# Rounding the attention's values into their padded places straight from PSUM

### Which function is being tuned?

```python
q = (x @ Wq + bq).reshape(B, T, N_Q, d).transpose(0, 2, 1, 3)
k = (x @ Wk + bk).reshape(B, T, N_KV, d).transpose(0, 2, 1, 3)
v = (x @ Wv + bv).reshape(B, T, N_KV, d).transpose(0, 2, 1, 3)
q = _rope(q)
k = _rope(k)
qg = q.reshape(B, N_KV, g, T, d)
scores = jnp.einsum('bhgnd,bhsd->bhns', qg, k) * (1.0 / jnp.sqrt(jnp.float32(d)))
mask = jnp.tril(jnp.ones((T, T), dtype=bool))
att = jax.nn.softmax(jnp.where(mask, scores, -jnp.inf), axis=-1)
y = jnp.einsum('bhns,bhsd->bhnd', att, v)
```

### Which lines change?

In the first step for each half, VectorE added the bias to the projected values in one operation from PSUM into `v_rows`, which released the bank; four copies then rounded the heads into their padded places, and four subtractions made the low parts. Now four additions, one for each head, write the rounded values from PSUM to their places, and the addition into `v_rows` comes after them and releases the bank. The four subtractions are a function of their own; for the first half they are placed behind the second half's rotation, for the second half directly behind the values. TensorE waits for the new counts.

```diff
--- before.py
+++ after.py
@@ -1734,17 +1734,21 @@
                 slot = ("V", f, 0)
                 tiles = slice(f * ST, (f + 1) * ST)
                 dve.wait_ge(ring_filled, SLOT_NO[slot] + 1)
-                nc.vector.tensor_tensor(v_rows[:, tiles, :], ps_f[SLOT_NO[slot] % NBANKS][:, 0:ST * CKV].rearrange("p (t c) -> p t c", c=CKV),
-                                        w.bv[:, :].unsqueeze(1).to_broadcast([P, ST, CKV]), ALU.add).then_inc(ring_dve, 1)
-                dve.wait_ge(ring_dve, taken_before(slot, False) + 1)
-                at = [(h, h % HP * PART, v_rows[:, tiles, h * DA:(h + 1) * DA]) for h in range(NKV)]
-                for h, c, v in at:
-                    last = nc.vector.tensor_copy(w.vals[:, tiles, h, c:c + DA], v)
-                last.then_inc(vals_step, 1)
-                dve.wait_ge(vals_step, 2 * f + 1)
-                for h, c, v in at:
-                    last = nc.vector.tensor_tensor(w.vals[:, tiles, h, c + LOW:c + LOW + DA], v, w.vals[:, tiles, h, c:c + DA].bitcast(F32),
-                                                   ALU.subtract)
+                src = ps_f[SLOT_NO[slot] % NBANKS][:, 0:ST * CKV].rearrange("p (t c) -> p t c", c=CKV)
+                bias = w.bv[:, :].unsqueeze(1).to_broadcast([P, ST, CKV])
+                for h in range(NKV):
+                    c, mine = h % HP * PART, slice(h * DA, (h + 1) * DA)
+                    nc.vector.tensor_tensor(w.vals[:, tiles, h, c:c + DA], src[:, :, mine], bias[:, :, mine], ALU.add)
+                nc.vector.tensor_tensor(v_rows[:, tiles, :], src, bias, ALU.add).then_inc(ring_dve, 1)
+
+            def low_values(f):
+
+                tiles = slice(f * ST, (f + 1) * ST)
+                dve.wait_ge(ring_dve, taken_before(("V", f, 0), False) + 1)
+                for h in range(NKV):
+                    c = h % HP * PART
+                    last = nc.vector.tensor_tensor(w.vals[:, tiles, h, c + LOW:c + LOW + DA], v_rows[:, tiles, h * DA:(h + 1) * DA],
+                                                   w.vals[:, tiles, h, c:c + DA].bitcast(F32), ALU.subtract)
                 last.then_inc(vals_step, 1)
 
             def maximum(u, n):
@@ -1810,10 +1814,14 @@
                         if (a, b) == (0, 1):
                             layernorm(1, range(ST // 2, ST))
                         rotate(a, b)
+                        if (a, b) == (1, 1):
+                            low_values(0)
                     if (kind, a, b) == ("V", 0, 0):
                         dve.wait_ge(w.ready, w.READY)
                     if kind == "V":
                         values(a)
+                        if a == 1:
+                            low_values(1)
                     if kind == "M":
                         maximum(a, b)
                     if kind == "Y":
@@ -2045,9 +2053,9 @@
                     pe.wait_ge(lows_dve if on_dve else lows_pool, count)
                     parts = [(w.vals[:, j, h, :], part) for part in (probs_hi, probs_lo)]
                 if m == 0:
+                    pe.wait_ge(vals_step, 1)
+                if m == FIRST_OF[2]:
                     pe.wait_ge(vals_step, 2)
-                if m == FIRST_OF[2]:
-                    pe.wait_ge(vals_step, 4)
                 if m == FIRST_OF[u] and u >= 2:
                     pe.wait_ge(sums_taken, u - 1)
                 c = n0 - f * SPAN
```

### What does the profiler show before the change?

The page is one execution under the profiler, slowest core; times in us unless marked ns, Lnnn a source line. Parts: engine busy times, 40 slices in busy tenths (PEclk is TensorE's granted clock), DMA queues, the critical chain, the costliest instruction groups (busy, mean ns, idle before and its releaser), DMA issues.

```text
span 386.4 us, 6499 instructions; the slowest of 8 cores (383.0 to 386.4 us)
## 1 busy us (share of the span) xinstructions
PE 370.7 (96%) x2179; PEld 283.4 (73%) x2179; DVE 272.8 (71%) x653; ACT 220.9 (57%) x486; POOL 200.4 (52%) x204
## 2 busy tenths in 40 slices
PE   7979999999999999999999999999989999999997
PEld 6847877778778878777777677787646677666786
DVE  3884886678769678767867987828774966771942
ACT  1885767376665565764666654533417496781532
POOL 2465475556665466466477676651416666520500
PEclk9988999999999999999999999999989999999999
DMA  7980102017020010000000000180000000000001
GB/s 174 313 214 1 57 0 70 0 34 218 29 68 2 0 54 2 2 2 0 2 0 3 1 1 3 63 232 5 0 0 1 2 3 0 0 2 0 3 0 56
DMA packets 9522, 15.59 MB, mean 40 GB/s; under 512 B 2705, under 2 KB 6418, under 8 KB 9362
## 3 DMA queue, kind: packets, MB, share of 16 engines
q1 hardware_dynamic: 8946, 14.92, 13.6%
q10 hardware_dynamic: 544, 0.26, 0.2%
HBM read 14.65 MB, written 0.52 MB: 39 GB/s over the span
## 4 chain that ended last, share of the span: by engine, by line
PE 78%; DVE 13%; issue 3%; ACT 3%; DMA 1%; POOL 1%; SPq 0%; DVEq 0%; POOLq 0%; ACTq 0%
PE proj L990 15%; PE ps_w L1101 11%; PE ps_o L1062 7%; PE ps_s L1041 7%; PE ps_o L1056 6%; PE ps_u L1075 5%; PE ps_y_c L2055 5%; PE ps_b_c L2032 2%; PE ps_f_c L1970 2%; DVE part_max_c L1754 2%; DVE vals_c L1742 2%; DVE qT L586 1%; DMA x_sb<-in_x 1%; PE bank_b L1401 1%; PE bank_a L1401 1%
## 5 line engine op out<-in xcount | busy, mean ns | idle before, releaser
L915 POOL TENSOR_TENSOR swapped<-swapped,sin_sb 128x512 f32<-128x512 f32 x40 | 53.3, 1335 | 39.5 <-ACT swapped L791 39.5
L939 POOL TENSOR_TENSOR v_dec_lo<-v_dec,v_dec_hi 128x512 fp32r<-128x512 f32 x28 | 36.3, 1295 | 38.2 <-ACT v_dec_hi L826 37.8
L990 PE MATMUL proj<-xnT_hi,wkq_hi 128*128 128x512 f32 x74 | 44.3, 599 | 0.0
L929 POOL TENSOR_TENSOR q_dec<-qT,outer_sb 128x512 f32<-128x512 f32 x28 | 41.1, 1468 | 4.1 <-DVE qT L586 2.5
L790 ACT ACTIVATE swapped<-proj 64x512 f32<-64x512 f32 x37 | 22.0, 595 | 28.1 <-PE proj L990 28.0
L1041 PE MATMUL ps_s<-qT,kT 128*128 128x512 f32 x64 | 34.2, 616 | 2.0 <-DVE qT L586 1.9
L1863 POOL TENSOR_TENSOR probs_lo_c<-probs_c,probs_hi_c 128x512 fp32r<-128x512 f32 (+3 forms) x29 | 27.9, 982 | 15.7 <-ACT probs_hi_c L1906 15.4
L835 ACT ACTIVATE oT_hi<-ps_o 128x512 fp32r<-128x512 f32 x28 | 16.6, 594 | 33.5 <-PE ps_o L1062 33.5
L815 ACT ACTIVATE v_dec<-v_rows,vdecay_sb 128x128 f32<-128x128 f32 x112 | 35.6, 389 | 0.3
L1062 PE MATMUL ps_o<-scores,v_rows 128*128 128x512 f32 x64 | 33.8, 611 | 0.9 <-issue 0.9
L586 DVE TENSOR_TENSOR qT<-qT,swapped 128x512 f32<-128x512 f32 x32 | 32.5, 1035 | 1.4 <-POOL swapped L915 1.4
(11 more groups left out here) (308 smaller groups left out, 970.2 us busy)
## 6 DMA issues: line engine op xcount, KB each, us to landing
raw_wo<-in_wo SPq DMA_DIRECT2D x4, 512.0 KB, 3.7
w<-in_w SPq DMA_DIRECT2D x2, 1024.0 KB
raw_kq<-in_wkq SPq DMA_DIRECT2D x3, 640.0 KB, 4.4
x_sb<-in_x SPq DMA_DIRECT2D x4, 256.0 KB, 5.8
rope_c<-in_a_rope SPq DMA_DIRECT2D x1, 1024.0 KB, 8.2
decay_sb<-in_decay SPq DMA_DIRECT2D x1, 768.0 KB, 11.5
outer_sb<-in_outer SPq DMA_DIRECT2D x1, 768.0 KB, 13.4
sel_in_c<-in_a_sel SPq DMA_DIRECT2D x1, 768.0 KB, 7.1
```

Source lines behind the costliest of these rows:

```text
L915: nc.gpsimd.tensor_tensor(swapped[:, r % NSWAP, :], swapped[:, r % NSWAP, :], sin[:, f * HALF:(f + 1) * HALF], ALU.mult)\
L929: nc.gpsimd.tensor_tensor(q_dec[:, s % 2, :, :], qT[:, f, :, i * P:(i + 1) * P], outer[:, g * GROUP:(g + 1) * GROUP, :], ALU.mult).then_in ...
L939: nc.gpsimd.tensor_tensor(v_dec_lo[:, n % 2, :], v_dec[:, n % 2, :], v_dec_hi[:, n % 2, :].bitcast(F32), ALU.subtract)\
L990: last = nc.tensor.matmul(dst, lhs(k, a), rhs(k, b), start=i == 0, stop=i == len(PRODUCTS) - 1)
```

### How long did it take before?

| | |
|---|---|
| median of 3 runs | 388.99 us (388.94 to 390.12) |
| the profiled execution's own time | 388.78 us |
| its span, slowest core | 386.4 us (cores 383.0 to 386.4) |
| TensorE busy | 370.7 us, 96% of the span |
| VectorE busy | 272.8 us, 71% |
| ScalarE busy | 220.9 us, 57% |
| GpSimd busy | 200.4 us, 52% |

### What happened to the run time?

The edit saved 1.3% of the run time.

The changed kernel takes 383.97 us (median of its runs, the undisturbed ones 383.64 to 384.1) against 388.94 us before (388.19 to 390.12) on the same chip. The ratio is 0.9871 with a 95% interval of 0.9847 to 0.9895, so 1.0 to 1.5% faster. One run of the five, at 428.23 us, had the cores of one die at a granted clock of 0.81 to 0.86; it is not counted.

A forecast was written before the change was run, and what follows sets the result against it. VectorE was taken to set the pace where the change acts, its copies held by GpSimd's operations. Gains of 2.6 + 0.8 + 1.0 less 0.4 made 4.0 us, giving 385.0 us, 8 times in 10 within 383.4 to 387.0.

The forecast's parts named there:

- 2.6 us, that the first maxima start when the first product is there: First half: VectorE free at about 278 with short additions, so row maxima start at about 279.9, not 282.5; 2.6 us gained.
- 1.0 us for the half clock behind TensorE's pause: Behind TensorE's pause ending at 282.8: half clock costs 1.0 of the 2.00 us from 286 to 288, counted as gained.
- 0.4 us lost to the subtractions at their new place: First half's subtractions, now before the second unit's maxima, meet GpSimd's rotation; 0.4 us lost.
- 0.8 us from the second half: Second half's values: copies of 1.48 us give way to about 0.7 us of additions; 0.8 us gained.
- The feared way to a slower kernel: First half: GpSimd holds the new additions too, bank free at about 282, not 277; about 390.2 us; slower by over 0.3%: 0.03.

### Why was the prediction right, and in which step it was not?

Main cause, shown: GpSimd's two bias additions (4.7 us) held VectorE's four small copies between SBUF tiles, so that they took 4.78 us, and the first row maxima, with TensorE's next products, waited behind them. The pause that this made in TensorE's work then brought half clock with it. With these additions cut to 8 of 256 columns and VectorE's code untouched, the copies took 0.56 us and the kernel 384.72 us against 388.52 (the kernel before, timed with this run and with the others below that are set against this number). The change gets the same by a path GpSimd doesn't hold: four additions that read one operand from PSUM took 0.61 us, and those that ran beside GpSimd's additions took as long as the one ahead of them, 0.22 us each. GpSimd's additions still took 4.72 us. The kernel went from 388.94 to 383.97 us (ratio 0.9847 to 0.9895), where 385.0 us had been forecast within 383.4 to 387.0.

The Trainium skill, "GPSIMD Engine Reference", section "1. Specifications", says that GpSimd shares its interfaces to SBUF with VectorE, with contention where a VectorE instruction runs in a mode that uses two ports or has two inputs in SBUF. The runs agree: subtractions with two SBUF inputs took 4.36 against 0.63 us, and additions with one input in PSUM were not slowed. The copies, with their one SBUF input, took 4.78 against 0.56 us; whether they ran in a mode that uses two ports no run shows.

Point by point, with the terms of the forecast sum:

- 2.6 us, that the first maxima start when the first product is there rather than behind the copies. Right: 2.55 us (6.43 against 3.88 us, median of eight cores, measured from the start of VectorE's last operation ahead of the first half's values; the points below are measured from there too). It needs both parts of the change. With rounding from PSUM but the subtractions left in place, these took 4.36 us and the maxima gained 0.57 us; with the subtractions moved but the copies kept, 0.67 us. The kernels took 386.42 and 386.74 us.
- 1.0 us for the half clock behind TensorE's pause. Right in kind, too small: seven idle products put into that pause of the kernel before kept the clock at 1.00, left the copies at 4.79 us, and brought VectorE's next rotation, that of the second half, 1.65 us forward (387.02 us against 388.52). The forecast had counted only the 2 us from 286 to 288, and the granted clock was already at 0.65 in the window from 284 to 286; priced in the same way, both windows make 0.7 + 1.0 = 1.7 us. In the changed kernel 1.38 us more was gained between the first maximum and that rotation. That is 0.27 us less, and the eight maxima took 3.54 us instead of 3.27. With the bias additions cut and VectorE's code untouched they took 3.54 us too, and with late maxima but full clock 3.27, so it comes with the early start and not with the new code. That VectorE then follows TensorE's products one by one is my reading.
- 0.4 us lost to the subtractions at their new place. Right: from the rotation to the second half's values it was 11.09 us instead of 10.59, and without the move it stayed at 10.59 to 10.63. The subtractions took 1.70 us there, beside GpSimd's rotation of 1.33 us, but most of it was off the path.
- 0.8 us from the second half, "copies of 1.48 us give way to about 0.7 us of additions". The step that failed. The amount came out, 0.90 us, but not from there, so that its size is right was luck. With the second half's copies put back in the changed kernel it took 383.87 us against 383.97, and the same time to the third unit's maxima. With only the subtractions moved and all copies kept, the stretch from values to maxima was already 2.44 us instead of 3.35: the second half's copies and subtractions took 1.12 and 0.63 us instead of 1.48 and 1.45. The forecast had left the second half's subtractions out. By the timelines, moving the first half's subtractions shifted the second half's values against GpSimd's operations, so that its subtractions fell into a pause of GpSimd; no run moved GpSimd's operations alone. What is saved beyond that only turns into a wait of VectorE for TensorE's product, 0.73 us in the changed kernel. Rounding from PSUM with the subtractions left in place also gives 2.45 us: either measure gives this term, and both together give it once.

The measured terms, 2.55 + 1.38 - 0.50 + 0.90, make 4.33 us, and that is also what the eight cores' median shows at the end of the span: nothing was given back later. The timed fall is 4.97 us with an interval of 4.1 to 6.0 (388.94 times 1.05% and 1.53%). The 0.6 us between the two wasn't traced to a cause. 4.33 us lies within that interval, cores reach the attention up to 3.3 us apart in the kernel before, and the changed kernel with the second half's copies put back, which keeps the same 4.3 us in the attention, fell by 4.37 us (383.87 against 388.24 us).

The feared way to a slower kernel, additions held as well and the PSUM bank freed late, did not occur: the bank was taken at 277.8 us, beside GpSimd's work. Its price, 390.2 us, had been given without a sum, and no run shows it.

### What carries over to other kernels?

When a small VectorE operation takes several times what others of its size take, look at what GpSimd does in the same microseconds. If its end coincides with the end of a GpSimd operation, read one input from PSUM while the bank is still held, or move the VectorE operation, and check that the next operation doesn't simply inherit the hold. Price a pause of TensorE together with the clock behind it: here filling a pause of 1.65 us with idle products, and nothing else, kept the clock up and gave 1.65 us back. And when two measures shorten the same stretch, undo each alone before giving both a share of the gain.

### What did the runs show of the hardware?

- A held operation seems to wait for a whole GpSimd operation rather than to run slower. Of the four copies before, two took 2257 and 2398 ns and the other two 181 ns each. Of the four subtractions put beside the same additions, two took 1764 and 2407 ns and two 211. Each of the long ones ended 0.05 to 0.09 us behind the end of one of GpSimd's two additions. GpSimd was hardly slowed: 4.72 us beside copies and beside additions from PSUM, and 1.33 against 1.28 us for its rotation with and without the subtractions beside it.
- After pauses of TensorE of 0.93 to 1.66 us amid short waits, the granted clock fell to 0.50 for some microseconds. In the kernel before (1.61 to 1.66 us) this met all eight cores. With only the subtractions moved (0.93 to 1.00 us) it met seven, and with the subtractions left in place (1.06 to 1.10 us) six, all running the same program. In the last of these the other two reached the next rotation 1.6 us earlier, and one of them had the shortest span of all, 380.4 us against 381.5 to 385.0.
